# A gated attention and feed-forward layer: another order of the stages within the sixteen steps of a batch element

**Profile.** The page is one execution under the profiler, slowest core; times in us unless marked ns, Lnnn a source line. Parts: engine busy times, 40 slices in busy tenths (PEclk is TensorE's granted clock), DMA queues, the critical chain, the costliest instruction groups (busy, mean ns, idle before and its releaser), DMA issues.

```text
span 856.5 us, 15301 instructions
## 1 busy us (share of the span) xinstructions
PE 758.8 (89%) x5378; PEld 688.9 (80%) x5378; DVE 625.0 (73%) x1715; ACT 564.9 (66%) x1437; POOL 263.8 (31%) x426
## 2 busy tenths in 40 slices
PE   4519989999999999998999999999999999999776
PEld 3416878888988888887988888888888888889676
DVE  4567976959687786958697786959596886869550
ACT  4214668676776867686776767686776768677631
POOL 2035233241413333241413333331513233331423
PEclk9855989999999999999999999999999999999998
DMA  7700433415242434325142434325152334334000
GB/s 229 170 0 1 110 82 84 116 46 145 53 105 68 110 88 116 90 61 143 40 109 66 108 89 116 90 68 137 39 130 61 92 88 116 88 84 106 20 7 19
DMA packets 76259, 74.67 MB, mean 87 GB/s; under 512 B 10917, under 2 KB 75142, under 8 KB 76182
## 3 DMA queue, kind: packets, MB, share of 16 engines
q1 hardware_dynamic: 76182, 73.69, 33.9%
HBM read 14.02 MB, written 4.19 MB: 21 GB/s over the span
## 4 chain that ended last, share of the span: by engine, by line
DVE 44%; PE 27%; ACT 17%; issue 6%; POOL 2%; SPq 2%; DMA 1%; POOLq 0%; ACTq 0%; DVEq 0%
DVE neg_max L648 9%; DVE probs L660 8%; ACT probs L744 7%; PE g_ps L804 6%; PE g_ps L806 6%; PE g_ps L805 6%; DVE pt_lo L587 6%; DVE ot_lo L587 5%; DVE inv_sums L658 3%; DVE v L563 3%; ACT xt L730 3%; ACT L744 2%; PE g_ps L849 2%; DVE q_stage L563 2%; PE sp_ps L836 2%
## 5 line engine op out<-in xcount | busy, mean ns | idle before, releaser
L744 ACT ACTIVATE probs<-sp_ps,neg_max 128x333 f32<-128x333 f32 x256 | 138.4, 541 | 187.6 <-DVE neg_max L648 185.2
L648 DVE TENSOR_REDUCE neg_max<-sp_ps 128x1 f32<-128x333 f32 x256 | 126.1, 493 | 72.5 <-PE sp_ps L829 71.1
L836 PE MATMUL sp_ps<-ident,probs 128*128 128x128 f32 (+1 forms) x768 | 134.8, 285 | 36.0 <-DVE probs L660 33.6
L836 PEld LDWEIGHTS sp_ps<-ident,probs 128*128 128x128 f32 (+1 forms) x768 | 90.3, 145 | 72.5 <-DVE probs L660 64.7
L768 ACT ACTIVATE pt_hi<-sp_ps 128x384 fp32r<-128x384 f32 x256 | 124.7, 487 | 31.3 <-PE sp_ps L836 31.3
L587 DVE TENSOR_TENSOR pt_lo<-sp_ps,pt_hi 128x384 fp32r<-128x384 f32 x256 | 140.1, 547 | 0.6 <-ACT pt_hi L768 0.6
L829 PE MATMUL sp_ps<-k_full,q_full 128*128 128x334 f32 x512 | 134.0, 344 | 0.0
L660 DVE TENSOR_SCALAR probs<-probs,inv_sums 128x333 f32<-128x333 f32 x256 | 109.4, 427 | 9.0
L849 PE MATMUL g_ps<-pt_hi,v 128*128 128x256 f32 (+1 forms) x384 | 109.4, 314 | 0.0
L849 PE MATMUL g_ps<-pt_lo,v 128*128 128x256 f32 (+1 forms) x384 | 98.7, 284 | 0.0
L482 POOL TENSOR_SCALAR neg_mean<-moments 128x3 f32<-128x3 f32 x16 | 3.1, 195 | 289.0 <-DVE moments L616 289.0
(11 more groups left out here) (127 smaller groups left out, 2010.1 us busy)
## 6 DMA issues: line engine op xcount, KB each, us to landing
q_full<-q_stage SPq DMA_DIRECT2D x256, 128.0 KB, 2.8
k_full<-k_stage SPq DMA_DIRECT2D x128, 167.0 KB, 3.0
x_in<-in_x SPq DMA_DIRECT2D x16, 256.0 KB
rows<-in_x SPq DMA_DIRECT2D x16, 256.0 KB, 3.3
out<-rows SPq DMA_DIRECT2D x32, 128.0 KB, 2.3
c_in<-in_ctx SPq DMA_DIRECT2D x16, 77.0 KB
rows<-in_L_xattn_Wkv SPq DMA_DIRECT2D x2, 512.0 KB, 5.3
wfc_in<-in_L_ffn_W_fc SPq DMA_DIRECT2D x1, 1024.0 KB, 8.8
```

What stands on the lines that cost most here:

```text
L648: nc.vector.tensor_reduce(neg_max[:, s % 4:s % 4 + 1], sp_ps[n % SHARED][:, 0:KEYS], AX.X, ALU.max, negate=True).then_inc(max_ready, 1)
L744: nc.scalar.activation(probs[s % 2][:, :], sp_ps[n % SHARED][:, 0:KEYS], ACT.Exp, bias=neg_max[:, s % 4:s % 4 + 1], accum_out=sums[:, s:s ...
L836: last = nc.tensor.transpose(sp_ps[n % SHARED][0:KROWS[c], c * P:(c + 1) * P], probs[n % 2][:, c * P:c * P + KROWS[c]], ident[:, :])
```

**Old kernel.**

- Time, median of 3 runs: 860.69 us (860.03 to 862.69)
- The profiled execution, its own time: 858.31 us
- Its span: 856.5 us, mean granted clock of TensorE 0.962
- TensorE busy: 758.8 us (89%)
- VectorE busy: 625.0 us (73%)
- ScalarE busy: 564.9 us (66%)
- GpSimd busy: 263.8 us (31%)
- Chain that ended last, by engine: VectorE 44%, TensorE 27%, ScalarE 17%, issue 6%

**Reference program.**

```python
x = x + tanh(g_xattn) * attention(layernorm(x), ctx)     # 8 heads of 64
x = x + tanh(g_ffn)   * ffn(layernorm(x))

def attention(latents, ctx):
    lat = layernorm(latents) * w_lat + b_lat
    med = layernorm(ctx) * w_med + b_med
    q = lat @ Wq
    k, v = split(concat([lat, med]) @ Wkv)               # 256 + 77 = 333 keys
    p = softmax(q @ k.T * 8)                             # per head
    return (p @ v) @ Wo

def ffn(y):
    h = gelu(mm(y, W_fc) + b_fc)                         # 256 -> 1024
    return mm(h, W_proj) + b_proj                        # 1024 -> 256
```

**Modification.** Only the list `FILL` changes. The statistics (`LN`) go from step 1 to step 0, `XT` from step 6 to step 3, while `XS` stays in step 6; the parts of `PJ` are shifted; `YT` goes from step 7 into step 8, between the first two banks of `K`; the four banks of `FC` go from step 8 to step 10, where they are alone; steps 7 and 9 are empty; and `Q`, `V` and the other two banks of `K`, which had a step each, are packed into steps 11 to 15. The work is the same.

```diff
 FILL = [
-    [("PJ", -2, 0, 0), ("PJ", -2, 0, 1)],
-    [("PJ", -2, 0, 2), ("LN", 1)],
-    [("PJ", -2, 0, 3)],
-    [("PJ", -2, 1, 0), ("PJ", -2, 1, 1)],
+    [("PJ", -2, 0, 0), ("LN", 1), ("PJ", -2, 0, 1)],
+    [("PJ", -2, 0, 2)],
+    [("PJ", -2, 0, 3), ("PJ", -2, 1, 0)],
+    [("PJ", -2, 1, 1), ("XT", 1)],
     [("WO", -1, 0)],
     [("WO", -1, 1)],
-    [("XT", 1), ("XS", 1), ("PJ", -2, 1, 2)],
-    [("YT", -1), ("PJ", -2, 1, 3)],
-    [("K", 1, 0), ("K", 1, 1), ("FC", -1, 0), ("FC", -1, 1), ("FC", -1, 2), ("FC", -1, 3)],
+    [("PJ", -2, 1, 2), ("XS", 1), ("PJ", -2, 1, 3)],
+    [],
+    [("K", 1, 0), ("YT", -1), ("K", 1, 1)],
+    [],
+    [("FC", -1, 0), ("FC", -1, 1), ("FC", -1, 2), ("FC", -1, 3)],
     [("Q", 1, 0)],
     [("V", 1, 0)],
-    [("V", 1, 1)],
-    [("K", 1, 2)],
-    [("K", 1, 3)],
+    [("K", 1, 2), ("V", 1, 1), ("K", 1, 3)],
+    [("V", 1, 2)],
     [("Q", 1, 1)],
-    [("V", 1, 2)],
 ]
```

**Predicted.** No engine full throughout: VectorE's chain paces the steps with projections, TensorE those with much of PJ, WO and FC. 0.85 + 2.3 - 1.0 - 0.8 = 1.35 us a row, 20 us over 15 rows, gives 841 us, range 823 to 861.

**Effect.** Change in run time: -1.6%.

The changed kernel takes 847.09 us (846.31 to 848.3) against 860.36 us for the kernel before, run beside it: a ratio of 0.9842, 95% interval 0.9819 to 0.9866. The forecast was 841 us, so the gain is 13.3 us where 20 had been expected, inside the range.

The account below looks back on a forecast made before the run.

Parts of the forecast that it names:

- 2.3 us out: Steps 3 to 6: with XT three steps ahead of XS, scale and bias and the high copy leave the chain, 2.3 us a row.
- 1.0 back in: Step 3: scale and bias on ScalarE ahead of the copy of the transposes keep an estimated 1.0 of 1.54 us on the chain.
- the wait of the output projection: Before WO's first product: TensorE's wait for the last head's low copy goes with the statistics in step 0, gaining 0.85 us a row.
- a later gelu: At FC after two empty steps: exponential and table load come later, so gelu ends later, costing an estimated 0.8 us a row.
- The way it could have become slower: Empty steps 7 and 9: TensorE waits 1.2 us more at each's transposes, 1.05 us a row worse, 876 us; slower 0.20.

**Why the prediction was right in direction and missed in size.**

**Main cause.** Over the steady rows (about 15, between the first and the last statistics of the second norm) the kernel became 25.1 us shorter, 709.1 to 684.0 us; the start gave back 12.9 us and the end 2.2, which leaves 10.0 us between the profiled executions and 13.3 between the medians. The larger part of the gain comes because x's transposes, done three steps ahead of their split, take the high copy of x off VectorE's path. Before, VectorE stood 1.9 us in every row for it (26.4 us in 14 rows), since transposes, scale and bias, high copy and low copy followed one another in one step. After the change that wait is gone, and 0.85 us a row comes back at the copy of the transposes, 12.0 us in 14 rows, because scale and bias now stand ahead of it on ScalarE. The net is 15 us, and the new order in steps 0 to 5 alone shortened the steady rows by 15.7 us; the other 9.4 us come with steps 6 to 15. Putting only the transposes of x back beside their split lengthened the steady rows from 684.0 to 705.9 us. The forecast took 2.3 us out for this and 1.0 back in. The measured waits are 1.9 and 0.85; this mechanism was right, and its sizes were near.

**The step that failed: the wait of the output projection.** It was forecast that TensorE's 0.85 us a row ahead of the output projection came from the statistics in the step before it, would go when they move one step earlier, and would count in full: 12.75 us over 15 rows. The wait did go, but with the statistics moved alone the kernel became slower, 865.3 against 860.7 us, and the time stood at the transposes of the scores instead: 25.1 us of waiting for the scaled probabilities where there had been 7.0. VectorE paces these steps: with the statistics moved alone it was idle for 168.2 us of the steady rows, against 168.0 before. The statistics take it the same time in either step, so TensorE's wait only showed where VectorE was late; it was no cost of its own. What was lost is busy time of VectorE, 545.0 us against 541.1: in 13 rows a scaling of the probabilities ran beside GpSimd's norm and took 0.68 us instead of 0.40. In the changed order the early statistics are worth something for another reason: with them back in step 1, the transposes of x, two steps behind them, waited 1.85 us a row for GpSimd's norm, 24.1 us in 13 rows, and the kernel stood at 862.2 us, the whole gain lost.

**What the sum lacked, in favour.** The later place of the first feed-forward product was booked only as a loss, 0.8 us a row for a later gelu. From the start of that product to the end of the next scaled probabilities the row took 10.94 us before (418.87 to 429.81) and 11.51 us after (466.88 to 478.39), which is 0.57 us longer; but three steps' probabilities are scaled in it, where there were two. And the new order of steps 6 to 15 as a whole gains: with the new order only in steps 0 to 5 the steady rows took 693.4 us, against 684.0 with all of it. Its trace shows TensorE waiting 13.4 us for the second norm, which the changed kernel does not, since y's transposes come a step later and behind a bank of K. And VectorE waits 74.6 us there for scores against 57.0; as the longest of these waits falls from 5.4 to 4.1 us, it fits that VectorE has the work of another step to do beside the long product. That last reading was not tried by itself.

So the sum came near the steady gain by luck, as two errors cancel: it gave the moves in steps 0 to 5 a gain of 0.85 + 2.3 - 1.0 = 2.15 us a row, 32 us, where 15.7 were measured, and the rest a loss of 12 us, where 9.4 were gained.

**What the sum lacked, against.** The steady rows gained 25.1 us, more than the 20 that were forecast; the start, up to the statistics of the first second norm, lost 12.9, which the forecast did not look at. There, in the first row, the quantised weights are made, beside the same list of steps. With the statistics in step 0, GpSimd takes the norm ahead of its broadcast of the gates. The norm waits for an input that lands at 42 us, and the broadcasts, done at 18 us before, come at 52.5; ScalarE's tanh and the split of a weight wait for them, and TensorE stands still for 21.9 us. The Trainium skill states in "GPSIMD Engine Reference", section 2.1, that the first call of a freshly loaded kernel pays about 6 us that no instruction in the profile shows; the trace agrees in size, with 5.65 us ahead of the first broadcast for which the profile shows neither an instruction nor a wait. Giving only the first row its old order back brought the time from 847.1 to 838.8 us, with the steady rows unchanged at 684.3 us. Without this one term the kernel stands 2 us under the 841 us that were forecast; with it, 6 us above. The other 3.4 us of the 12.9 stay open.

**The way it could have become slower.** It was said that steps 7 and 9, left without fill, might make TensorE wait 1.2 us more at each. Over 140 to 780 us TensorE's waits for the probabilities rose from 7.0 to 12.8 us in all, about 0.4 us a row, and in the row whose product starts at 466.88 us the last transposes ahead of it waited 0.23 us. So the core's softmax was for the most part covered by the work of the steps around.

**To carry to other kernels.**

When stages are moved inside a software pipeline, keep the ledger of the engine that paces the steps: its busy time plus its waits make up the stretch, and a wait on another engine is worth its length only if the pacing engine's idle time falls with it. Moves depend on one another (the early transposes are worth nothing without the early statistics, and the early statistics alone cost time), so price them together or chain them by what each stage needs. And look up every place that runs the same list with other work merged into it: the start ate half of the steady gain, 9.5 of its 12.9 us by the place of one stage in the first row.

**What the runs showed of the hardware.**

In the end of the changed kernel TensorE's first feed-forward product ran at half clock for longer than before. The windows of 3 us from the start of y's transposes, the kernel before and then the one after (start and end us, length, busy us and instructions of TensorE, its weight loads, VectorE, ScalarE, GpSimd, granted clock, DMA share, GB/s):

```profile
833.00:836.00 3.00, 2.87 (x13) 2.57 (x14) 1.08 (x3) 1.88 (x2) 0.55 (x1) 0.50 0.00 0
836.00:839.00 3.00, 3.00 (x25) 3.00 (x25) 0.00 (x0) 0.84 (x2) 0.42 (x1) 0.93 0.12 44
```

```profile
821.00:824.00 3.00, 1.59 (x7) 1.19 (x7) 0.69 (x1) 1.88 (x2) 0.41 (x1) 0.50 0.00 0
824.00:827.00 3.00, 3.00 (x16) 3.00 (x16) 0.00 (x0) 0.73 (x2) 0.00 (x0) 0.50 0.00 0
```

Before, a part of the second product stood between y's transposes and the first product, and TensorE was busy 2.87 of the first 3 us; after, that part is done earlier, TensorE is busy 1.59 us, and the next window is still at 0.50, 1.2 GHz, with 16 matmuls where there had been 25. The lower clock fits the 2.2 us that the end lost, but the order of the stages is not shown to be its cause. With the statistics moved alone, the order at the end is that of the kernel before: TensorE was busy 2.86 us of the 3 us from 839 us on, the next window still stood at 0.52 with 16 matmuls, and the end took 28.4 us. In the other four kernels tried the end took 28.0 to 28.7 us, 28.5 in the one with the old order in steps 6 to 15.

In this trace a switch of ScalarE's table costs what its row says: in the changed kernel the exponential's last record ends at 470.03, the load runs from 470.05 for 1.28 us, and the gelu starts at 471.35. The Trainium skill, "ScalarE: Activation LUTs", section "What ACT_TABLE_LOAD costs", gives 1283 ns for the load, which agrees, and 2.66 us for a switch with its drain; here the whole gap is 1.32 us, and the measurement decides.
